# Head, norm ahead of the experts and tail of a two-pass cross-attention kernel reordered

**Trace summary.** The page is one execution under the profiler, slowest core; times in us unless marked ns, Lnnn a source line. Parts: engine busy times, 40 slices in busy tenths (PEclk is TensorE's granted clock), DMA queues, the critical chain, the costliest instruction groups (busy, mean ns, idle before and its releaser), DMA issues.

```text
span 634.5 us, 15144 instructions
## 1 busy us (share of the span) xinstructions
PE 556.4 (88%) x6326; PEld 275.4 (43%) x6326; DVE 288.6 (45%) x711; ACT 430.9 (68%) x486; POOL 181.0 (29%) x204
## 2 busy tenths in 40 slices
PE   2658879999899999999999989999999999999643
PEld 1444444545444554455554444434434443443230
DVE  5643846564775336642521252233444353432433
ACT  1225646776767777686869988998699869878300
POOL 4784834566568125750010001000010000000000
PEclk9658999999999999999999999999999999999856
DMA  7382482638656612561920292067028310000000
GB/s 188 81 262 101 132 274 75 177 111 243 188 162 181 222 27 48 155 232 37 186 86 28 66 199 81 5 159 162 6 58 176 94 35 28 2 1 10 1 0 12
DMA packets 42379, 68.13 MB, mean 107 GB/s; under 512 B 10651, under 2 KB 32275, under 8 KB 42306
## 3 DMA queue, kind: packets, MB, share of 16 engines
q1 hardware_dynamic: 33858, 41.28, 24.9%
q0 software_dynamic: 6144, 24.58, 11.7%
q10 hardware_dynamic: 2304, 1.25, 0.8%
HBM read 35.20 MB, written 18.83 MB: 85 GB/s over the span
## 4 chain that ended last, share of the span: by engine, by line
PE 55%; issue 14%; ACT 10%; DVE 7%; DMA 6%; POOL 4%; SPq 2%; ACTq 1%; POOLq 0%; DVEq 0%
PE ps L437 20%; PE ps L421 11%; ACT probs L953 9%; PE ps L415 7%; DMA ctx_tokens<-in_ctx 4%; PE ps L361 3%; PE ps L552 2%; DMA out_sums<-in_x_tok 1%; SPq L679 1%; PE ps L486 1%; PE ps L353 1%; DMA mask_q<-in_mask 1%; PE ps L473 1%; PE ps L479 1%; PE ps L355 1%
## 5 line engine op out<-in xcount | busy, mean ns | idle before, releaser
L953 ACT ACTIVATE probs<-ps 124x1024 f32<-124x1024 f32 (+1 forms) x416 | 399.7, 1024 | 107.7 <-PE ps L421 105.9
L437 PE MATMUL ps<-probs,values 124*9 124x256 f32 (+1 forms) x3328 | 219.5, 382 | 2.3 <-DVE out_sums L1283 2.2
L421 PE MATMUL ps<-q_side,k_side 63*124 63x256 bf16 (+1 forms) x1664 | 163.0, 281 | 13.0 <-ACT probs L953 11.2
L421 PEld LDWEIGHTS ps<-q_side,k_side 63*124 63x124 bf16 (+1 forms) x1664 | 97.0, 132 | 87.4 <-ACT probs L953 58.6
L437 PEld LDWEIGHTS ps<-probs,values 124*9 124x9 f32 (+1 forms) x3328 | 71.0, 90 | 93.3 <-issue 39.0
L415 PE MATMUL ps<-bias_g,bias_w 64*124 64x512 bf16 (+1 forms) x416 | 86.4, 412 | 11.2 <-ACT probs L953 8.0
L864 POOL TENSOR_TENSOR post_rstd<-post_rstd,power 128x2 f32<-128x2 f32 x12 | 8.4, 704 | 166.4 <-DVE post_rstd L1331 166.4
L415 PEld LDWEIGHTS ps<-bias_g,bias_w 64*124 64x124 bf16 (+1 forms) x416 | 27.7, 130 | 54.6 <-ACT probs L953 30.8
L810 POOL DMA_DIRECT2D mask_q<-in_mask x16 | 8.9, 556 | 135.1 <-DVE checks L1259 114.2
L1200 DVE SCALAR_TENSOR_TENSOR k_swapped<-ps,beta_products,k_sin_sb 32x496 f32<-32x496 f32 (+2 forms) x64 | 40.4, 631 | 0.9
L1269 DVE TENSOR_REDUCE sample_max<-ps 128x8 f32<-128x512 f32 x32 | 20.5, 686 | 40.2 <-PE ps L381 40.2
(11 more groups left out here) (196 smaller groups left out, 535.8 us busy)
## 6 DMA issues: line engine op xcount, KB each, us to landing
k_side<-k_scratch SPq DMA_DIRECT2D x24, 400.2 KB, 8.9
k_side<-k_parts SPq DMA_DIRECT2D x48, 124.0 KB, 2.4
k_scratch<-k_parts POOLq DMA_DIRECT2D x16, 372.0 KB, 4.5
v_scratch<-values POOLq DMA_DIRECT2D x4, 936.0 KB, 9.4
values<-v_scratch SPq DMA_DIRECT2D x4, 936.0 KB, 14.4
v_scratch<-v POOLq DMA_DIRECT2D x12, 288.0 KB, 4.1
mask_q<-in_mask POOLq DMA_DIRECT2D x8, 400.5 KB, 3.9
mask_q<-in_mask POOLq DMA_DIRECT2D x8, 400.0 KB, 3.6
```

The source lines that it names most:

```text
L421: last = pe.matmul(ps[0:width, bank, SQ * i:SQ * (i + 1)], kst[rows, j % 2, 2 * g + i, at], qst[rows, j % 2, 2 * g + i, :], start=not bias ...
L437: last = pe.matmul(ps[32 * i:32 * i + VC, ACC + g // 2, SQ * (g % 2):SQ * (g % 2) + SQ], v[0:rows, j % 2, t, h, :], p[0:rows, u % 4, SQ * ...
L953: act.activation(p[0:rows, u % 4, :], ps[0:rows, s:s + 2, :].rearrange("p a n -> p (a n)"), ACT.Exp)\
```

**Timings so far.**

| | before |
|---|---|
| median of 3 runs | 635.01 us (633.54 to 638.91) |
| the profiled execution, its own time | 636.33 us |
| its span in the trace | 634.5 us |
| busy in the span: TensorE, ScalarE, VectorE, GpSimd | 556.4, 430.9, 288.6, 181.0 us |
| mean granted clock of TensorE | 0.946 of full speed |
| first and last exponential of the loop, start | 42.16 us and about 592 us |

**Reference program.**

```python
x = x + xattn0(norm(x), ctx)      # norms inside with gamma, beta; 16 heads of 8; rotated q, k; bias; softmax; sigmoid gate
x = x + tanh(norm(x) @ W @ A1 @ A2 + bias)
x = x + xattn1(norm(x), ctx, mask)
x = x + moe(norm(x))

def moe(x):                        # gate_W (128, 8), expert_W (8, 128, 128)
    p = softmax(maximum(x @ gate_W + gate_b, 1e-4))
    top = one_hot(top_k(p, 2))     # the two best of 8 experts
    w = maximum(p, 0.1)
    w = w / sum(w over the two)
    comb = where(top, w, 0)
    y = einsum("bsd,edf->bsef", x, expert_W) + expert_b
    return einsum("bsef,bse->bsf", y, comb) / 2
```

**Patch.** In the head the weights of the first attention are scaled by gamma as soon as they are loaded, ahead of the statistics of x, and their scaled form lies in a part of the probabilities' buffer. The second chunk's tokens are loaded by GpSimd's queue and no longer by SyncE's. GpSimd makes all three parts of the first tile's keys of the first attention, with the casts that ScalarE made, and does the second attention's parts of that tile and both stores after it. TensorE computes the sample of scores ahead of the second chunk's values. The centring of x for its second half moves from slot 21 to slot 33 of the first batch, and the sum of x and its norm on GpSimd to a later place.

Ahead of the experts the norm is taken by token: the gate's and the experts' weights are centred once (in batch 4), TensorE turns x so that a token lies on a partition, and the reciprocal deviation is a factor of the gate's scores and of the combining weights (comb_r). The experts then multiply x itself. The residual comes from the turned x and no longer from the base product. The quotient of the sums is taken before the checks on them (take_sums, check_sums). In the tail the expert products go to banks 0 to 3, ahead of the gate's steps; ScalarE scales the products of the second tile and VectorE adds them as a tree; the decision on the checks comes last.

```diff
-CENTRE_X_AT = ((0, 19), (0, 21))
+CENTRE_X_AT = ((0, 20), (0, 33))
...
+CENTRE_EXPERTS_AT = (NB, 24)
 def expert_at(j, slot):
-    steps = (8, 10, 11, 13, 14, 24, 25, 27, 30)
+    steps = (8, 10, 22, 24, 26, 29)
...
-        w0, w0s = sb("w0", [128, 4, 128]), sb("w_scaled_sb", [128, 4, 128])
+        w0, w0s = sb("w0", [128, 4, 128]), p[:, 3, 0:512].rearrange("p (i d) -> p i d", d=D)
...
+            def centre_experts():
+                pe.wait_ge(expert_in, 16 * N_EXPERT)
+                fill(LOW, "gate_w")
+                pe.matmul(ps[:, LOW, 0:E], centre[:], gw[:], start=True, stop=True).then_inc(made[LOW], 1)
+                for i, bank in enumerate((HIGH, LOW)):
+                    fill(bank, "expert_w", i)
+                    pe.matmul(ps[:, bank, :], centre[:], ew[:, 4 * i:4 * i + 4, :].rearrange("p e d -> p (e d)"), start=True, stop=True)\
+                      .then_inc(made[bank], 1)
+            def expert(b, t, banks):
+                for i, bank in enumerate(banks):
+                    last = pe.matmul(ps[:, bank, :], x[:, b * SQ + 128 * t:b * SQ + 128 * t + 128],
+                                     ew[:, 4 * i:4 * i + 4, :].rearrange("p e d -> p (e d)"), start=True, stop=True)
+                    last.then_inc(made[bank] if bank in made else last_made, 1)
             def experts(b, k):
...
-                    post_mean(HIGH, ("mean", norm), b)
-                elif k == 2:
-                    post_var(LOW, ("var", norm), norm)
-                elif k == 3:
-                    post_spread(HIGH, ("spread", norm), norm)
-                elif k == 4:
-                    pe.wait_ge(seen[HIGH], side.of(HIGH, "spread", norm))
-                    pe.wait_ge(expert_in, 16 * N_EXPERT)
+                    fill(HIGH, "xt", b)
+                    for t in range(TT):
+                        last = pe.matmul(ps[:, HIGH, 128 * t:128 * t + 128], x[:, b * SQ + 128 * t:b * SQ + 128 * t + 128], ident[:],
+                                         start=True, stop=True)
+                    last.then_inc(made[HIGH], 1)
+                    pe.wait_ge(gw_centred, 1)
                     fill(LOW, "gate", b)
                     for t in range(TT):
-                        last = pe.matmul(ps[:, LOW, E * t:E * t + E], xn[:, b * SQ + 128 * t:b * SQ + 128 * t + 128], gw[:],
+                        last = pe.matmul(ps[:, LOW, E * t:E * t + E], x[:, b * SQ + 128 * t:b * SQ + 128 * t + 128], gw[:],
                                          start=True, stop=True)
                     last.then_inc(made[LOW], 1)
-                elif k == 5:
-                    pe.wait_ge(gate_step, GATE_STEPS * (b + 1))
+                elif k == 2:
+                    pe.wait_ge(gate_step, GATE_STEPS * b + 17)
                     fill(HIGH, "comb", b)
                     for t in range(TT):
                         last = pe.transpose(ps[0:E, HIGH, 128 * t:128 * t + 128], comb[:, t, :], ident[:])
                     last.then_inc(made[HIGH], 1)
-                elif k == 6:
+                elif k == 3:
                     pe.wait_ge(seen[HIGH], side.of(HIGH, "comb", b))
                     fill(LOW, "base", b)
                     for t in range(TT):
-                        pe.matmul(ps[:, LOW, 128 * t:128 * t + 128], x[:, b * SQ + 128 * t:b * SQ + 128 * t + 128], ident[:],
-                                  start=True, stop=False)
-                        last = pe.matmul(ps[:, LOW, 128 * t:128 * t + 128], comb_t[:, 128 * t:128 * t + 128], eb[:],
-                                         start=False, stop=True)
+                        last = pe.matmul(ps[:, LOW, 128 * t:128 * t + 128], comb_t[:, 128 * t:128 * t + 128], eb[:], start=True, stop=True)
                     last.then_inc(made[LOW], 1)
                 else:
-                    t = k - 7
-                    for i, bank in enumerate((LOW, HIGH)):
-                        fill(bank, "expert", b, t)
-                        pe.matmul(ps[:, bank, :], xn[:, b * SQ + 128 * t:b * SQ + 128 * t + 128],
-                                  ew[:, 4 * i:4 * i + 4, :].rearrange("p e d -> p (e d)"), start=True, stop=True)\
-                          .then_inc(made[bank], 1)
+                    for bank in (LOW, HIGH):
+                        fill(bank, "expert", b, k - 4)
+                    expert(b, k - 4, (LOW, HIGH))
...
+                if (j, slot) == CENTRE_EXPERTS_AT:
+                    centre_experts()
...
-            for k in range(2):
-                keys(0, 1, k)
+            keys(0, 1, 0)
             for c in range(2):
                 sample(0, c)
             turn_maxima(0)
-            keys(0, 1, 2)
+            for k in (1, 2):
+                keys(0, 1, k)
...
                     values(w)
                 beside(j, 2 * pair + 1)
             pick(NJ - 1)
-            for k in range(4):
+            for k in range(2):
+                experts(NB - 1, k)
+            for t in range(TT):
+                expert(NB - 1, t, (2 * t, 2 * t + 1))
+            for k in (2, 3):
                 experts(NB - 1, k)
             pe.wait_ge(least_ready, 1)
-            fill(LOW, "least")
-            pe.transpose(ps[0:1, LOW, 0:128], least[:], ident[:]).then_inc(made[LOW], 1)
-            for k in range(4, 9):
-                experts(NB - 1, k)
...
+                    if b < NB - 1:
+                        sp.wait_ge(seen[HIGH], side.of(HIGH, "expert", b, t))
+                    else:
+                        sp.wait_ge(y_done, t + 1)
...
                 sp.dma_start(G["bias_g"][:, t0:t1, :], G["bias_q"][:, t0:t1, :]).then_inc(bias_in[n], 16)
-            for n in range(2):
...
+                if k < 2 * NB:
+                    pool.wait_ge(seen[HIGH], side.of(HIGH, "var", k))
+                else:
+                    pool.wait_ge(e_var, k - 2 * NB + 1)
                 pool.tensor_tensor(prs[:], prs[:], power[:, 0:TT], ALU.pow).then_inc(post_pow, 1)
...
                     pool.dma_start(tok[0:LAST, KT - 1, :], G["ctx"][0, SK - LAST:SK]).then_inc(tok_in[n], 16)
+            def ones_of_values(slot):
+                pool.memset(v[:, slot].rearrange("p t h c -> p (t h c)"), 1.0).then_inc(values_set, 1)
+            def all_parts(n):
+                w = CHUNK_KEYS[n][1] - CHUNK_KEYS[n][0]
+                pool.wait_ge(seen[LOW], side.of(LOW, "k0", 0, n))
+                pool.tensor_tensor(ka[:, n, 0:w], ka[:, n, 0:w], kb[:, 0:w], ALU.add).then_inc(k0_full, 1)
+                pool.wait_ge(k0_full, n + 1)
+                if n == 0:
+                    pool.tensor_copy(kp0[:, n, 0, 0:w], ka[:, n, 0:w]).then_inc(hi0, 1)
+                pool.wait_ge(hi0, n + 1)
+                pool.tensor_tensor(ka[:, n, 0:w], ka[:, n, 0:w], kp0[:, n, 0, 0:w], ALU.subtract).then_inc(rest0, 1)
+                pool.wait_ge(rest0, n + 1)
+                if n == 0:
+                    pool.tensor_copy(kp0[:, n, 1, 0:w], ka[:, n, 0:w]).then_inc(mid0, 1)
+                pool.wait_ge(mid0, n + 1)
+                pool.tensor_tensor(kp0[:, n, 2, 0:w], ka[:, n, 0:w], kp0[:, n, 1, 0:w], ALU.subtract).then_inc(lo0, 1)
+            def second_parts(n):
+                w = CHUNK_KEYS[n][1] - CHUNK_KEYS[n][0]
+                pool.wait_ge(seen[HIGH], side.of(HIGH, "k1", 0, n))
+                pool.tensor_tensor(k1[:, n, 0:w], k1[:, n, 0:w], kp1[:, n, 0, 0:w], ALU.subtract).then_inc(rest1, 1)
+                pool.wait_ge(mid1, n + 1)
+                pool.tensor_tensor(kp1[:, n, 2, 0:w], k1[:, n, 0:w], kp1[:, n, 1, 0:w], ALU.subtract).then_inc(lo1, 1)
+            load_tokens(1)
             pool.memset(power[:], -0.5).then_inc(power_set, 1)
             pool.memset(qst[:].rearrange("p s h n -> p (s h n)").bitcast(F32), 0.0).then_inc(zero_rows, 1)
             pool.wait_ge(power_set, 1)
             power_of(*CHUNKS[0])
+            pool.memset(v1s[:].rearrange("p s t h c -> p (s t h c)"), 1.0).then_inc(values_set, 1)
             x_power(0, 0, 2)
             ones_of_keys(0, 0, H8 // 2)
+            power_of(*CHUNKS[1])
+            ones_of_values(0)
+            all_parts(0)
             for n in (2, 3):
                 load_tokens(n)
-            power_of(*CHUNKS[1])
-            pool.memset(v[:, 0].rearrange("p t h c -> p (t h c)"), 1.0).then_inc(values_set, 1)
-            pool.memset(v1s[:].rearrange("p s t h c -> p (s t h c)"), 1.0).then_inc(values_set, 1)
-            parts(0, 0)
-            store_keys(0, 0)
             pool.memset(zeros[:], 0.0).then_inc(zeroed, 1)
-            parts(0, 1)
-            store_keys(0, 1)
+            second_parts(0)
+            all_parts(1)
+            second_parts(1)
+            for n in range(2):
+                store_keys(0, n)
             power_of(CHUNKS[2][0], KT)
             ones_of_keys(1, 0, H8)
-            pool.memset(v[:, 1].rearrange("p t h c -> p (t h c)"), 1.0).then_inc(values_set, 1)
+            ones_of_values(1)
             parts(0, 2)
             store_keys(0, 2)
...
-                if b == 1:
```

(168 more changed lines are left out.)

**Estimate beforehand.** It took the tail as one serial chain, the loop's start as bound by GpSimd's power, and TensorE as nearly full afterwards. 635.0 - 10 (tail) - 3 (head) - 1.5 (second pass) = 620.5 us, 615.5 to 626.5 in 8 of 10 cases.

**Outcome.** The kernel now needs 3.2% less time.

The changed kernel takes 616.38 us (median of 4 runs, 613.76 to 616.63) against 635.8 us (633.54 to 638.91, 4 runs). The ratio is 0.968, with a 95% interval of 0.963 to 0.973: 3.2% faster. The span of its profiled execution is 614.4 us, 20.1 us less than before.

A forecast was written before the change was run, and what follows sets the result against it.

The forecast's parts named there:

- the tail: After the last exponential: one serial chain at a low clock, so what leaves it is time saved; about 10 us.
- the head: Ahead of the loop: weights stop waiting for the token load, start still behind GpSimd's power for the last tiles; 3 us.
- the loop: In the loop's second pass: three batches each lose a mean, a variance and half the base product; 1.5 us.
- The way it named to a slower time: GpSimd's late power starts the loop 12 us late and stalls the first batches; about 640 us; slower had 0.02.
- the quotient taken before the checks on the sums: In the tail: starting the reciprocal in PSUM, ahead of the checks, gives 0.9 us.
- from x complete to the gate scores: In the tail: two transposes, statistics by token, power and postponed checks take about 4.4 us instead of 8.0; 3.6 saved.
- the gate's steps: In the tail, up to 613.41 us: stay about as long, with the expert matmuls, 6.58 us, moved under them.
- from the combining weights to the last add of y: End part of the tail: 13.5 us before, about 7.9 after; 5.6 saved.
- the steps up to the first add: In the tail's end part: transpose, copy and a bias product without the residual; 2.3 us.
- 0.3 us of small steps: In the tail's end part: small steps counted as 0.3 us of the about 7.9.

**Why the prediction was right, and where its terms were off.**

The prediction gave 620.5 us (615.5 to 626.5) with 0.93 for over 1% faster; 616.38 us lies in it, 4.1 us below its middle and near its lower end. Its terms were 10 us for the tail, 3 for the head and 1.5 for the loop; the traces show 11.4, 1.9 and 6.7. So the tail was forecast with its mechanism, the head in part, and the loop hardly. Part of the hit is luck: three changes in the loop that it did not price, 5.1 us gained and 2.5 and 3.1 us lost, cancel but for half a microsecond. The way it named to a slower time, a loop that starts 12 us late behind GpSimd, did not occur.

**The main cause: the tail.** After the last exponential the kernel is a chain of small steps, and 11.4 of the 20.1 us by which the span shrank come out of it (41.59 to 30.15 us from the last copies of the sums to the end). The prediction said 10 us. Its parts: the quotient taken before the checks on the sums, and x with it, 0.9 said and 1.05 measured (from the last matmul of the sums to x complete, 5.25 to 4.20 us); from x complete to the gate scores 3.6 said and 3.85 measured (7.97 to 4.12 us), some 0.9 of it the decision on the checks that no longer stands there; the gate's steps unchanged, measured 0.2 longer; from the combining weights to the last add of y 5.6 said and 6.5 measured (13.49 to 6.97 us). With only the expert matmuls put back behind the gate's steps the tail took 34.55 us, so that one place is worth 4.4 us. The other 7.0 us of the tail are read from the two traces; no run took the norm by token, the split of the last additions between two engines or the early quotient out alone. The gain of the end part was sized 0.9 us too small: the steps up to the first add were set at 2.3 us by the pace of the old tail and took 1.75, and 0.3 us of small steps did not show. With the expert matmuls ahead of it, the bias product takes 0.71 us, at a granted clock of 0.83 of full speed between 600 and 605 us; with the experts behind it, it took 1.22 us, at 0.50 between 601 and 606 us.

**The step that failed: the loop.** The prediction gave the loop 1.5 us; it gave 6.7 us, in four parts, of which it had only the first, and too small.

- The three batches that run beside the experts became 2.56, 2.32 and 2.29 us shorter, 7.2 us together. The prediction had 0.5 us for each. It set the 51.33 us of ScalarE beside the 56.53 us of TensorE in a stretch of 60 without saying which is the limit, and it left out the spread of the norm. Whole batches show TensorE as the limit: in batch 6 its busy time fell from 54.79 to 52.42 us and the batch from 58.20 to 55.80, with the same 3.4 us idle, while ScalarE's idle time went from 8.6 to 6.3 us. With overwritten matmuls of the shapes that had been taken out put back, TensorE's busy time was 54.42 us and the batch 57.80. The mean, the variance, the spread and the residual's transposes take 0.7, 0.6, 0.7 and 1.0 us in the batch before; the sum of the rows, less 0.7 for the new transposes, would have given 2.3.
- Batch 4 became 2.5 us longer, which the prediction did not price. The centring of the gate's and the experts' weights takes TensorE 0.39 and 1.96 us in it, and its busy time rose by 1.96 us (51.90 to 53.86), its idle time by 0.5. This is read from the trace; no run left it out.
- Batch 0 became 5.1 us shorter. The move of one centring of x, which the prediction passed over, did this: with it back in its old slot batch 0 took 96.9 us instead of 91.4. There TensorE stood 2.84 us for VectorE with no scores made ahead, since VectorE had itself stood 4.03 us for ScalarE, and the granted clock was down behind it (0.83 in the 10 us from 90 us before the change, 0.68 from 88 us with the old slot put back).
- Batch 1 gave 3.1 us back. With the reciprocal first, the PSUM bank that holds the numerator is released only after the product, and TensorE waits 1.56 us for it when it folds weights; behind that its clock was at 0.70 of full speed over 10 us. With the sums copied out first, as before, batch 1 took 78.6 us instead of 81.8 and the kernel 614.64 us. But the wait alone does not cost this: with the same wait and either the early centring or the old head, the clock stayed at 1.00 and batch 1 took 78.8 us. So the loss is the clock. Why it fell in one timing and not in the others, and whether it needs the wait to fall, stays open.

**The head.** The prediction gave 3 us, as the power of the last tiles stays behind GpSimd's work for two key tiles. The profiled pair shows 1.9 us. With the old head under the new loop the loop started at 52.09 us, against 49.3 in the mean of six runs with the new one, 2.8 us; against the 50.73 us of the kernel before that mean is 1.5 us. So the term was somewhat too large, and the bound was read only in part: the power does follow GpSimd's stores, but GpSimd stands idle ahead of it. It waits 2.37 us (0.63 before) for VectorE's copy of the second chunk's values, which TensorE now makes behind the sample of scores. In the trace the power (at 40.90 us) could not have started before 38.10 us in any case, when VectorE had its operand ready; that is at most 2.8 us more, and no run tried the values first.

The sample of scores, from which the shift of the exponentials is taken, starts little earlier, at 31.18 us instead of 32.00, though the first keys are sent 5.4 us earlier (18.98 instead of 24.43 us). GpSimd issues token loads (3.11 us for two of them) ahead of the second attention's parts, ScalarE stands 4.85 us for one of these parts in its own order, and behind it sends the last third of the queries at 24.51 us; TensorE starts the sample at 31.18 us, released by that transfer, which takes 6.6 us where the median of the six is 2.0. That the order of those loads costs it was not tried.

On the clock, the Trainium skill, page "TensorE: Matmul & The Clock Gate", Part 1, says that the engine's clock is 1.2 or 2.4 GHz according to how busy it has been recently. The tail agrees: 0.50, the lower of the two, from 600 to 620 us before the change, and 0.83, a mix of both, from 600 to 605 us after it, with the expert matmuls ahead. Batch 1 agrees only in part: with the same wait of 1.56 us, and with TensorE busy the same 7.62 us of the first 10 us of the batch, the clock stayed full in two of the runs and fell in four.

**What to carry to other kernels.**

In a tail of small steps, put the big matmuls that need only the early result ahead of the decision that weighs them, and let a second engine take part of the weighing: here the two, with the residual taken out of the bias product, moved 13.5 us to 7.0, and the place of the matmuls alone was 4.4 of that. To price side work in a full loop, compare busy and idle time over one whole period: here the engine whose idle time stayed the same was the limit, and each microsecond of busy time put on it or taken from it was one of the loop. When an order is changed to serve the last batch, look at what the same function does in the other batches: here the earlier result made TensorE wait 1.56 us for a bank in batch 1, which cost next to nothing by itself, but four kernels of six with it lost 3 us there to a slower clock.

**What had not been expected of the hardware.**

A wait of 1.56 us of TensorE at the same place cost nothing in two runs (batch 1 in 78.8 us, clock 1.00) and 3.0 us in four, the changed kernel among them (81.8 us), where the granted clock then showed 0.70 over 10 us; TensorE's busy time around the wait was the same in all six. And starts of the loop in six runs with the same head lay between 48.36 and 50.20 us, so that a change of 1 us in the head can't be read from one pair of traces.
